# The end of a fused attention and FFN layer: three elementwise steps dealt anew to ScalarE, VectorE and GpSimd

## The chip, the cores and the metric

The kernel runs on one core of a Trainium2 chip. Its time is the device time of one execution in microseconds (us). Before the change the median of three runs is 920.01 us (919.76 to 920.03). A core has five engines with their own instruction streams, which wait for each other through semaphores: TensorE (PE, matmuls; PEld is its weight load), VectorE (DVE), ScalarE (ACT), GpSimd (POOL) and SyncE (SP), which here only issues DMAs. Tiles live in SBUF; TensorE writes its results to PSUM, which has eight banks of 128 x 512 fp32.

## The reference

Two sequences of 512 tokens with 512 features pass through one layer. All is fp32.

```
xn = layernorm(x)                                  # x: 2 x 512 x 512
s  = attention(xn, wq, wk, wv, wo)                 # 32 query heads, 8 key/value heads, window of 128
g  = silu( (silu(xn @ gate) * (xn @ up)) @ down )  # gate, up, down dequantised from ints; inner width 1792
x  = x + s * g
```

The last line is what the change is about. The kernel calls the attention result s `y`. The sum (...) @ down is `acc`, so that the outer silu of `acc` is g.

## The kernel before

The 1024 tokens are eight tiles of 128 rows (`TT = 8`), each 128 x 512. The attention comes first and leaves `y` in SBUF. The FFN (`ffn_block`) then goes through the inner width of 1792 in seven pairs of 128-wide blocks (`PAIRS = 7`). Each fp32 product is done as three passes over a high and a low part (`three_passes`, L36 to L38). For a pair, TensorE forms gate and up for two halves of the tokens in PSUM banks 0 to 3; ScalarE takes the inner silu (L268), VectorE multiplies (L319), ScalarE and GpSimd split the product into its high and low part (L276, L298), and meanwhile VectorE, ScalarE and GpSimd dequantise and split the next weights (L152, L154, L162, L167). The down products of the pair before run in between: `down` writes tile t into PSUM bank 4 + t % 4, six matmuls a tile, and `accumulate` (L323, VectorE) adds it from there to `acc[:, t, :]`.

After the last pair only its eight down tiles are left, and the outer silu, the product with y and the addition of x follow tile by tile:

- TensorE: `down(PAIRS, t, True)` for the eight tiles. Tile t waits until `accumulate` of tile t - 4 has freed its bank.
- VectorE: `accumulate(PAIRS, t)`, and from t = 2 on `join(t - 2)` behind it; then the joins of tiles 6 and 7.
- ScalarE: silu of `acc[:, t, :]` in place, SBUF to SBUF (L290), as soon as tile t is accumulated.
- GpSimd: for tiles 0 to 6, `acc * y` in place (L311), behind the silu.
- VectorE in `join(t)`: `res = acc + res` (L334), where `res` holds x, loaded by one DMA of 2 MB long before (L223). For tile 7 VectorE also does the product with y itself (L330).
- SP: a store of 256 KB for each tile as soon as it is joined (L226), then a wait for all eight.

Each engine runs its own list strictly in order, and the order is written out by hand. Nothing plans it at build time. The queues are fed from these loops, and the semaphores `down_ready`, `acc_done`, `gate_done`, `gated`, `joined` hand a tile from one engine to the next.

Of the kernel before, what the change touches and what calls it, by code (L numbers as in the profile page):

```python
# [9 lines left out]
ALU = mybir.AluOpType  # L10
ACT = mybir.ActivationFunctionType
# [5 lines left out]
TT = TOK // P  # L17
# [9 lines left out]
def wait(eng, sem, count):  # L27

    if isinstance(count, int) and count <= 0:
        return  # L30
    eng.wait_ge(sem, count)
# [138 lines left out]
def ffn_block(nc, sh, fw, x, out):  # L170
# [4 lines left out]
    with ExitStack() as ctx:  # L175
        sb = lambda name, shape, dt=F32: ctx.enter_context(nc.sbuf_tensor(name, shape, dt))
        sem = lambda name: ctx.enter_context(nc.semaphore(name))
# [4 lines left out]
        acc = sb("ffn_acc", [P, TT, HID])  # L182
        res = sb("res", [P, TT, HID])
        ps = sh.ps
        ps_down = ps[:, 4:8, :]
        silu_done = sem("silu_done")
        mid_done = sem("mid_done")
        mid_hi_done = sem("mid_hi_done")
# [3 lines left out]
        res_in = sem("res_in")  # L192
        gate_done = sem("gate_done")
        gated = sem("gated")
        last_gated = sem("last_gated")
        joined = sem("joined")
        stored = sem("stored")
        block = ctx.enter_context(nc.Block())
# [1 line left out]
        def pieces(n, last, e):  # L200

            if last:
                return [(at, *IN_LAST[at]) for at in BESIDE_LAST[e]]
            return [(at, *IN_BODY[at]) for at in BESIDE[e] if not (first(n) and at < EARLY)]

        def first(n):
            return isinstance(n, int) and n == 0

        def over_pairs(eng, body):

            body(0, False)
            with eng.Fori(1, PAIRS - 1) as n:
                body(n, False)
            body(PAIRS - 1, True)

        @block.sync
        def _(sp):
            def body(n, last):
                for e in range(4):
                    for at, kind, ii, ahead in pieces(n, last, e):  # L220
                        fw.load(sp, n, at, kind, ii, n + ahead if ahead else n)
            over_pairs(sp, body)
            sp.dma_start(res[:, :, :], x.rearrange("(t p) h -> p t h", p=P)).then_inc(res_in, 16)  # L223
            for t in range(TT):
                sp.wait_ge(joined, t + 1)
                sp.dma_start(out[t * P:(t + 1) * P, :], res[:, t, :]).then_inc(stored, 16)  # L226
            sp.wait_ge(stored, 16 * TT)

# [34 lines left out]
        @block.scalar  # L263
        def _(act):
            def silu(n, e):
                act.wait_ge(gu_ready, n * 8 + (2 * e + 1))
                wait(act, mid_done, n * 4 + (e - 1))
                act.activation(sil[:, e % 2, :], ps[:, 2 * (e % 2) + GATE, :], ACT.Silu).then_inc(silu_done, 1)  # L268

            def hi_of_mid(n, e):  # L270
                ii, hf = ORDER[e]
                act.wait_ge(mid_done, n * 4 + (e + 1))
                if e < 2 and not first(n):

                    act.wait_ge(down_ready, n * TT - (TT - 4 * (e + 1)))
                act.activation(mid_hi[:, ii, hf * 512:(hf + 1) * 512], mid[:, e % 2, :], ACT.Copy).then_inc(mid_hi_done, 1)  # L276

            def body(n, last):
                for e in range(4):
                    split = pieces(n, last, e)  # L280
                    for at, kind, ii, _ahead in split[:1]:
                        fw.hi(act, n, at, kind, ii)
                    silu(n, e)
                    for at, kind, ii, _ahead in split[1:]:
                        fw.hi(act, n, at, kind, ii)
                    hi_of_mid(n, e)
            over_pairs(act, body)
            for t in range(TT):
                act.wait_ge(acc_done, ZEROED + TT * (PAIRS - 1) + t + 1)
                act.activation(acc[:, t, :], acc[:, t, :], ACT.Silu).then_inc(gate_done, 1)  # L290

        @block.gpsimd
        def _(pool):
            def split_mid(n, e):
                ii, hf = ORDER[e]
                pool.wait_ge(mid_hi_done, n * 4 + (e + 1))
                cols = slice(hf * 512, (hf + 1) * 512)
                pool.tensor_tensor(mid_lo[:, ii, cols], mid[:, e % 2, :], mid_hi[:, ii, cols].bitcast(F32),  # L298
                                   ALU.subtract).then_inc(mid_split, 1)

            def body(n, last):
                for e in range(4):
                    for at, kind, ii, _ahead in pieces(n, last, e):
                        fw.lo(pool, n, at, kind, ii)
                    split_mid(n, e)
            for t in range(0, TT, TT // ZEROED):
                pool.memset(acc[:, t:t + TT // ZEROED, :], 0.0).then_inc(acc_done, 1)
            over_pairs(pool, body)
            for t in range(TT - 1):
                pool.wait_ge(gate_done, t + 1)  # L310
                pool.tensor_tensor(acc[:, t, :], acc[:, t, :], sh.y[:, t, :], ALU.mult).then_inc(gated, 1)  # L311

        @block.vector
        def _(dve):
            def middle(n, e):
                dve.wait_ge(gu_ready, n * 8 + (2 * e + 2))
                dve.wait_ge(silu_done, n * 4 + (e + 1))
                wait(dve, mid_split, n * 4 + (e - 1))
                dve.tensor_tensor(mid[:, e % 2, :], sil[:, e % 2, :], ps[:, 2 * (e % 2) + UP, :], ALU.mult).then_inc(mid_done, 1)  # L319

            def accumulate(after, t):
                dve.wait_ge(down_ready, after * TT + (t + 1 - TT))
                dve.tensor_tensor(acc[:, t, :], ps_down[:, t % 4, :], acc[:, t, :], ALU.add).then_inc(acc_done, 1)  # L323

            def join(t):
                if t == 0:
                    dve.wait_ge(res_in, 16)
                if t == TT - 1:
                    dve.wait_ge(gate_done, TT)
                    dve.tensor_tensor(acc[:, t, :], acc[:, t, :], sh.y[:, t, :], ALU.mult).then_inc(last_gated, 1)  # L330
                    dve.wait_ge(last_gated, 1)
                else:
                    dve.wait_ge(gated, t + 1)
                dve.tensor_tensor(res[:, t, :], acc[:, t, :], res[:, t, :], ALU.add).then_inc(joined, 1)  # L334

            def body(n, last):
                for e in range(4):
                    for at, _kind, _ii, _ahead in pieces(n, last, e):
                        fw.dequantise(dve, n, at)
                    middle(n, e)  # L340
                    if e < 2 and not first(n):
                        for t in range(4 * e, 4 * e + 4):
                            accumulate(n, t)
            dve.wait_ge(acc_done, ZEROED)
            over_pairs(dve, body)
            for t in range(TT):
                accumulate(PAIRS, t)
                if t >= 2:
                    join(t - 2)
            for t in range(TT - 2, TT):  # L350
                join(t)


def attention_block(nc, sh, fw, x, wq, wk, wv, wo, cos_in, sin_in, causal_in, keep_in, ident_in):
# [611 lines left out]
def build(nc, a, out):  # L966
    with ExitStack() as ctx:
        sh = Shared(nc, ctx)
        x = a["L0_attn_x"].rearrange("b s h -> (b s) h")
        fw = FfnWeights(sh, [a[f"L0_ffn_{m}_{v}"] for m in ("gate", "up", "down") for v in "wzs"])  # L970
        attention_block(nc, sh, fw, x, a["L0_attn_wq"], a["L0_attn_wk"], a["L0_attn_wv"], a["L0_attn_wo"],
                        a["rope_cos"], a["rope_sin"], a["causal"], a["keep"], a["ident"])
        ffn_block(nc, sh, fw, x, out.rearrange("b s h -> (b s) h"))
# [34 lines left out]
```

## Time and profile before

| what | value |
| --- | --- |
| median of three runs | 920.01 us |
| the profiled execution's own time | 920.5 us |
| its span, first to last instruction | 918.7 us |
| granted TensorE clock, mean of the span | 0.991 |
| busy: PE, DVE, ACT, POOL | 879.1, 656.0, 449.5, 460.9 us |

The slices of the span show TensorE at work nearly throughout; only in the last of 40 it does less:

```profile
PE   4779999999999999999999999999988999999996
DVE  7867778687777877877777787778645656666656
POOL 3344554555465555446455545644436435435436
PEclk9989999999999999999999999999999999999998
```

Each digit is the busy share of a fortieth of the span in tenths. PEclk is the granted clock in tenths of full speed. All that the change touches lies in the last one, from about 901 us to 918.7 us. The timeline lists instructions in order of time: start, duration, engine, line, operation, what is written from what, and in brackets how long the engine had been idle before and who released it. Where it says x2, two rows are merged and the duration is of both.

### The profile page before, as it was taken

The page shows a single profiled execution, that of the slowest core. Times are in us where ns is not written, and L with a number is a line of the kernel's source. Part 1 is how long each engine was busy: PE and PEld are TensorE (multiplying, and loading weights), DVE is VectorE, ACT ScalarE, POOL GpSimd, SP SyncE. Part 2 cuts the span into 40 slices and gives each one's busy share as a digit, 9 for nine tenths or more (in the row PEclk, how much of TensorE's full clock was granted, in tenths as well). Part 3 has the DMA queues.
Part 4 walks back from the last instruction along what each step waited for, and adds up shares of the span by engine and source line. Part 5 has one row for each costly group of instructions (what it writes and reads, how often), then busy time and mean ns, then how long its engine had stood idle before and what let it go on. Part 6 is the DMA issues. An engine that isn't in the chain of part 4 may idle for free. (4 is left out here: it accounts for less than half of the span.)

```text
span 918.7 us, 14390 instructions
## 1 busy us (share of the span) xinstructions
PE 879.1 (96%) x4384; PEld 741.6 (81%) x4384; DVE 656.0 (71%) x1069; ACT 449.5 (49%) x1241; POOL 460.9 (50%) x358
## 2 busy tenths in 40 slices
PE   4779999999999999999999999999988999999996
PEld 3668888888888888888888888888766888888885
DVE  7867778687777877877777787778645656666656
ACT  3345565655556566555656656564633223223223
POOL 3344554555465555446455545644436435435436
PEclk9989999999999999999999999999999999999998
DMA  8010110101011011101101100112107565446442
GB/s 242 10 57 24 36 43 28 35 26 44 23 34 46 23 34 36 33 23 45 35 23 45 34 23 23 23 37 68 35 1 200 132 184 160 108 144 171 136 162 92
DMA packets 84443, 61.43 MB, mean 67 GB/s; under 512 B 3648, under 2 KB 71616, under 8 KB 84416
## 3 DMA queue, kind: packets, MB, share of 16 engines
q1 hardware_dynamic: 83696, 59.98, 22.9%
q10 hardware_dynamic: 720, 1.11, 0.3%
q8 instruction: 14, 0.23, 0.1%
q14 instruction: 13, 0.11, 0.0%
HBM read 58.98 MB, written 2.10 MB: 66 GB/s over the span
## 5 line engine op out<-in xcount | busy, mean ns | idle before, releaser
L36 PE MATMUL ps<-xt_hi,w_lo 128*128 128x512 f32 x608 | 239.6, 394 | 9.4 <-DVE work L867 3.8
L37 PE MATMUL ps<-xt_lo,w_hi 128*128 128x512 f32 x608 | 237.7, 391 | 0.0
L38 PE MATMUL ps<-xt_hi,w_hi 128*128 128x512 f32 x608 | 237.3, 390 | 0.0
L768 POOL TENSOR_TENSOR q_lo<-work,q_hi 128x512 fp32r<-128x512 f32 x64 | 82.8, 1293 | 173.7 <-ACT q_hi L659 173.7
L773 POOL TENSOR_TENSOR pt_lo<-kept,pt_hi 128x512 fp32r<-128x512 f32 x112 | 142.8, 1293 | 32.0 <-ACT pt_hi L680 32.0
L36 PEld LDWEIGHTS ps<-xt_hi,w_lo 128*128 128x128 f32 x608 | 114.8, 189 | 34.3 <-issue 9.5
L38 PEld LDWEIGHTS ps<-xt_hi,w_hi 128*128 128x128 f32 x608 | 114.4, 188 | 24.5
L37 PEld LDWEIGHTS ps<-xt_lo,w_hi 128*128 128x128 f32 x608 | 114.8, 189 | 21.3
L669 ACT ACTIVATE probs<-ps,neg_max 128x128 f32<-128x128 f32 x256 | 90.7, 366 | 58.2 <-DVE neg_max L880 58.2
L680 ACT ACTIVATE pt_hi<-kept 128x512 fp32r<-128x512 f32 x112 | 69.2, 633 | 67.7 <-DVE kept L890 67.7
L36 PE MATMUL ps<-wo_hi,o_lo 128*128 (+1 forms) x256 | 99.8, 390 | 2.5 <-issue 2.5
L38 PE MATMUL ps<-wo_hi,o_hi 128*128 (+1 forms) x256 | 99.6, 389 | 0.0
L37 PE MATMUL ps<-wo_lo,o_hi 128*128 (+1 forms) x256 | 99.6, 389 | 0.0
L675 ACT ACTIVATE probs<-probs,inv 128x128 f32<-128x128 f32 x256 | 81.6, 390 | 17.1 <-DVE inv L884 17.1
L167 POOL TENSOR_TENSOR w_lo<-work,w_hi 128x512 fp32r<-128x512 f32 x42 | 57.2, 1366 | 58.9 <-ACT w_hi L162 58.9
L659 ACT ACTIVATE q_hi<-work 128x512 fp32r<-128x512 f32 x64 | 40.5, 632 | 93.5 <-DVE work L867 93.5
L890 DVE TENSOR_TENSOR kept<-ps,keep_sb 128x512 f32<-128x512 f32 x112 | 72.6, 684 | 16.8 <-PE ps L562 16.8
L896 DVE TENSOR_TENSOR o_lo<-ps,o_hi 128x512 fp32r<-128x512 f32 x64 | 44.3, 692 | 53.8 <-ACT o_hi L684 53.8
L298 POOL TENSOR_TENSOR mid_lo<-mid,mid_hi 128x512 fp32r<-128x512 f32 x28 | 43.7, 1561 | 67.4 <-ACT mid_hi L276 67.4
L36 PE MATMUL ps<-k_hi,q_lo 128*128 128x256 f32 (+1 forms) x256 | 76.5, 299 | 0.0
L486 POOL TENSOR_TENSOR w_lo<-work,w_hi 128x512 fp32r<-128x512 f32 x48 | 61.6, 1292 | 24.9 <-ACT w_hi L481 24.9
L37 PE MATMUL ps<-k_lo,q_hi 128*128 128x256 f32 (+1 forms) x256 | 72.1, 282 | 0.0
(80 smaller groups left out, 1720.8 us busy)
## 6 DMA issues: line engine op xcount, KB each, us to landing
work<-L_attn_wq SPq DMA_DIRECT2D x32, 256.0 KB, 2.8
work<-L_attn_wo SPq DMA_DIRECT2D x32, 256.0 KB, 2.7
work<-L_ffn_gate_w SPq DMA_DIRECT2D x14, 256.0 KB, 3.8
work<-L_ffn_gate_z SPq DMA_DIRECT2D x14, 256.0 KB, 4.7
work<-L_ffn_gate_s SPq DMA_DIRECT2D x14, 256.0 KB, 5.7
work<-L_ffn_up_w SPq DMA_DIRECT2D x14, 256.0 KB, 4.1
work<-L_ffn_up_z SPq DMA_DIRECT2D x14, 256.0 KB, 4.6
work<-L_ffn_up_s SPq DMA_DIRECT2D x14, 256.0 KB, 4.9
```

Source lines behind the costliest of these rows:

```text
L36: pe.matmul(out, stat[1], mov[0], start=first, stop=False)
L37: pe.matmul(out, stat[0], mov[1], start=False, stop=False)
L38: return pe.matmul(out, stat[0], mov[0], start=False, stop=last)
L167: pool.tensor_tensor(lo, self.sh.dq(at % Shared.DQ), hi.bitcast(F32), ALU.subtract).then_inc(self.sh.w_split, 1)
L486: pool.tensor_tensor(lo, raw[p % RING][:, :], hi.bitcast(F32), ALU.subtract).then_inc(w_split, 1)
L669: act.activation(probs[:, h, :], ps_score[:, h, 1, :], ACT.Exp, bias=neg_max[:, h:h + 1], accum_out=total[:, h:h + 1]).then_inc(exp_done, 1)
L675: act.activation(probs[:, h, :], probs[:, h, :], ACT.Copy, scale=inv[:, h:h + 1]).then_inc(probs_ready, 1)
L680: act.activation(pt_hi[:, w, :], kept[:, w, :], ACT.Copy).then_inc(pt_hi_done, 1)
L768: pool.tensor_tensor(lo, roped[:, (5 * b + i) % 2, :], hi.bitcast(F32), ALU.subtract).then_inc(rope_split, 1)
L773: pool.tensor_tensor(pt_lo[:, w, :], kept[:, w, :], pt_hi[:, w, :].bitcast(F32), ALU.subtract).then_inc(pt_split, 1)
L890: dve.tensor_tensor(kept[:, w, :].rearrange("p (h c) -> p h c", h=GQ), ps_pt.rearrange("p (h c) -> p h c", h=GQ), keep[:, w, :].unsqueeze( ...
L896: dve.tensor_tensor(o_lo[:, j % 2, :, :], ps_o.rearrange("p (h c) -> p h c", h=GQ), o_hi[:, j % 2, :, :].bitcast(F32), ALU.subtract).then_ ...
```

## The change

In the tail behind the last pair, the outer silu no longer goes back into `acc` in SBUF but into PSUM, into bank t % 4 (`gate_of`), one of the four that gate and up used before. VectorE multiplies it from there by y and writes the product into `acc` (`gate`, tile by tile, one tile behind `accumulate`). GpSimd no longer multiplies; it adds x for tiles 0 to 6 (`res = acc + res`) and signals `joined`. Tile 7 is added by VectorE, which signals `last_joined`. ScalarE gets a wait from t = 4 on, until the product of tile t - 4 has freed its bank. The first add on GpSimd and the last on VectorE wait for x.

```diff
+        gate_of = lambda t: ps[:, t % 4, :]
...
             for t in range(TT):
-                sp.wait_ge(joined, t + 1)
+                if t < TT - 1:
+                    sp.wait_ge(joined, t + 1)
+                else:
+                    sp.wait_ge(last_joined, 1)
...
                 act.wait_ge(acc_done, ZEROED + TT * (PAIRS - 1) + t + 1)
-                act.activation(acc[:, t, :], acc[:, t, :], ACT.Silu).then_inc(gate_done, 1)
+                wait(act, gated, t - 3)
+                act.activation(gate_of(t), acc[:, t, :], ACT.Silu).then_inc(gate_done, 1)
...
             for t in range(TT - 1):
-                pool.wait_ge(gate_done, t + 1)
-                pool.tensor_tensor(acc[:, t, :], acc[:, t, :], sh.y[:, t, :], ALU.mult).then_inc(gated, 1)
+                if t == 0:
+                    pool.wait_ge(res_in, 16)
+                pool.wait_ge(gated, t + 1)
+                pool.tensor_tensor(res[:, t, :], acc[:, t, :], res[:, t, :], ALU.add).then_inc(joined, 1)
...
-            def join(t):
-                if t == 0:
-                    dve.wait_ge(res_in, 16)
-                if t == TT - 1:
-                    dve.wait_ge(gate_done, TT)
-                    dve.tensor_tensor(acc[:, t, :], acc[:, t, :], sh.y[:, t, :], ALU.mult).then_inc(last_gated, 1)
-                    dve.wait_ge(last_gated, 1)
-                else:
-                    dve.wait_ge(gated, t + 1)
-                dve.tensor_tensor(res[:, t, :], acc[:, t, :], res[:, t, :], ALU.add).then_inc(joined, 1)
+            def gate(t):
+                dve.wait_ge(gate_done, t + 1)
+                dve.tensor_tensor(acc[:, t, :], gate_of(t), sh.y[:, t, :], ALU.mult).then_inc(gated, 1)
...
                 accumulate(PAIRS, t)
-                if t >= 2:
-                    join(t - 2)
-            for t in range(TT - 2, TT):
-                join(t)
+                if t >= 1:
+                    gate(t - 1)
+            gate(TT - 1)
+            dve.wait_ge(res_in, 16)
+            dve.wait_ge(gated, TT)
+            dve.tensor_tensor(res[:, TT - 1, :], acc[:, TT - 1, :], res[:, TT - 1, :], ALU.add).then_inc(last_joined, 1)
```

VectorE's list at the end of the program, before. L323 is `accumulate`, L334 the addition of x, L330 the product of tile 7; the semaphores that a row waits for stand in brackets:

```order
L319 TENSOR_TENSOR mid<-sil,ps 128x512 [waits mid_split,silu_done,gu_ready]
L323 TENSOR_TENSOR ffn_acc<-ps,ffn_acc 128x512 [waits down_ready] x3
L334 TENSOR_TENSOR res<-ffn_acc,res 128x512 [waits gated,res_in]
L323 TENSOR_TENSOR ffn_acc<-ps,ffn_acc 128x512 [waits down_ready]
L334 TENSOR_TENSOR res<-ffn_acc,res 128x512 [waits gated]
...
L334 TENSOR_TENSOR res<-ffn_acc,res 128x512 [waits gated] x2
L330 TENSOR_TENSOR ffn_acc<-ffn_acc,y 128x512 [waits gate_done]
L334 TENSOR_TENSOR res<-ffn_acc,res 128x512 [waits last_gated]
```

VectorE's list at the same place, in the changed kernel, whose lines are numbered anew: L331 is `accumulate`, L335 the product with y, L354 the addition of x for tile 7:

```order
L327 TENSOR_TENSOR mid<-sil,ps 128x512 [waits mid_split,silu_done,gu_ready]
L331 TENSOR_TENSOR ffn_acc<-ps,ffn_acc 128x512 [waits down_ready] x2
L335 TENSOR_TENSOR ffn_acc<-ps,y 128x512 [waits gate_done]
L331 TENSOR_TENSOR ffn_acc<-ps,ffn_acc 128x512 [waits down_ready]
L335 TENSOR_TENSOR ffn_acc<-ps,y 128x512 [waits gate_done]
...
L331 TENSOR_TENSOR ffn_acc<-ps,ffn_acc 128x512 [waits down_ready]
L335 TENSOR_TENSOR ffn_acc<-ps,y 128x512 [waits gate_done] x2
L354 TENSOR_TENSOR res<-ffn_acc,res 128x512 [waits gated,res_in]
```

Between the accumulations now stand products, which read one operand from PSUM, in place of additions, which read both from SBUF; the first stands one accumulation earlier. VectorE had 17 operations in the tail (eight accumulations, eight additions, one product) and has 17 again (eight accumulations, one addition, eight products).

GpSimd's last rows before, and then in the changed kernel:

```order
L298 TENSOR_TENSOR mid_lo<-mid,mid_hi 128x512 [waits mid_hi_done]
L311 TENSOR_TENSOR ffn_acc<-ffn_acc,y 128x512 [waits gate_done] x7
L175 UNCONDITIONAL_BRANCH
```

```order
L304 TENSOR_TENSOR mid_lo<-mid,mid_hi 128x512 [waits mid_hi_done]
L319 TENSOR_TENSOR res<-ffn_acc,res 128x512 [waits gated,res_in]
L319 TENSOR_TENSOR res<-ffn_acc,res 128x512 [waits gated] x6
L175 UNCONDITIONAL_BRANCH
```

GpSimd has seven operations of the same shape as before, but they now stand behind VectorE's product and not behind ScalarE's silu.

## Rows read from the trace of the kernel before

**Rows 1.** The chain that ended last, two pieces: start us, us, what

```profile
905.88 0.60 DVE ffn_acc L323
906.49 1.10 DVE res L334
```

**Rows 2.** Timeline of TensorE: the last matmul of tile 0 and of tile 7

```profile
900.82 0.39 PE L38 MATMUL ps<-w_hi,mid_hi 128*128 128x512 f32 x1
...
910.34 0.39 PE L38 MATMUL ps<-w_hi,mid_hi 128*128 128x512 f32 x1
```

**Rows 3.** Timeline of VectorE in the tail

```profile
901.25 0.69 DVE L323 TENSOR_TENSOR ffn_acc<-ps,ffn_acc 128x512 f32<-128x512 f32 x1 [0.67 <-PE ps L38]
...
903.97 0.69 DVE L323 TENSOR_TENSOR ffn_acc<-ps,ffn_acc 128x512 f32<-128x512 f32 x1 [0.67 <-PE ps L38]
904.58 1.31 DVE L334 TENSOR_TENSOR res<-ffn_acc,res 128x512 f32<-128x512 f32 x1
905.81 0.68 DVE L323 TENSOR_TENSOR ffn_acc<-ps,ffn_acc 128x512 f32<-128x512 f32 x1
...
908.12 1.18 DVE L334 TENSOR_TENSOR res<-ffn_acc,res 128x512 f32<-128x512 f32 x1
...
911.52 1.15 DVE L334 TENSOR_TENSOR res<-ffn_acc,res 128x512 f32<-128x512 f32 x1
...
914.87 0.68 DVE L330 TENSOR_TENSOR ffn_acc<-ffn_acc,y 128x512 f32<-128x512 f32 x1
915.58 0.69 DVE L334 TENSOR_TENSOR res<-ffn_acc,res 128x512 f32<-128x512 f32 x1
```

**Rows 4.** Timeline of ScalarE in the tail, first silu

```profile
901.98 0.63 ACT L290 ACTIVATE ffn_acc<-ffn_acc 128x512 f32<-128x512 f32 x1 [0.73 <-DVE ffn_acc L323]
```

**Rows 5.** Timeline of GpSimd in the tail

```profile
902.68 1.29 POOL L311 TENSOR_TENSOR ffn_acc<-ffn_acc,y 128x512 f32<-128x512 f32 x1
...
905.40 1.64 POOL L311 TENSOR_TENSOR ffn_acc<-ffn_acc,y 128x512 f32<-128x512 f32 x1
907.23 1.52 POOL L311 TENSOR_TENSOR ffn_acc<-ffn_acc,y 128x512 f32<-128x512 f32 x1 [0.19 <-ACT ffn_acc L290]
...
910.64 1.48 POOL L311 TENSOR_TENSOR ffn_acc<-ffn_acc,y 128x512 f32<-128x512 f32 x1 [0.19 <-ACT ffn_acc L290]
912.34 1.46 POOL L311 TENSOR_TENSOR ffn_acc<-ffn_acc,y 128x512 f32<-128x512 f32 x1 [0.22 <-ACT ffn_acc L290]
```

**Rows 6.** SP: the last three stores, and the landing of those around 914.37

```profile
914.37 0.93 SPq L226 DMA_DIRECT2D out<-res  x2
916.30 0.33 SPq L226 DMA_DIRECT2D out<-res  x1
DMA to landing us min/median/max: 2.0/2.1/2.2
```

**Rows 7.** Stores and load of x by line: landing; engines and DMA in one stretch

```profile
DMA to landing us min/median/max: 2.0/2.0/2.2
L223 SPq DMA_DIRECT2D res<-L_attn_x x1: 434/434/434, 876.8 to 876.8; - x1
DMA to landing us min/median/max: 10.6/10.6/10.6
915.00:916.00 1.00, 0.00 (x0) 0.00 (x0) 0.96 (x2) 0.00 (x0) 0.00 (x0) 0.50 0.81 301
```

**Rows 8.** Groups by line and shape: names, shapes, count | busy us, mean ns

```profile
L865 DVE TENSOR_TENSOR ps<-ps,cos 128x512 f32<-128x512 f32 x80 | 56.0, 700 | 2.8
L867 DVE TENSOR_TENSOR work<-ps,work 128x512 f32<-128x512 f32 x80 | 55.4, 692 | 2.7
L154 DVE TENSOR_TENSOR work<-work 128x512 f32<-128x512 f32 x42 | 49.4, 1176 | 1.4
L298 POOL TENSOR_TENSOR mid_lo<-mid,mid_hi 128x512 fp32r<-128x512 f32 x28 | 43.7, 1561 | 67.4 <-ACT mid_hi L276 67.4
```

**Rows 9.** Timeline of GpSimd elsewhere: two operations back to back

```profile
602.57 2.56 POOL L486 TENSOR_TENSOR wo_lo<-work,wo_hi 128x512 f32 x2 [1.77 <-ACT wo_hi L481]
```

More of the change, by code:

```diff
@@ L194, in ffn_block @@
         gated = sem("gated")
-        last_gated = sem("last_gated")
+        last_joined = sem("last_joined")
         joined = sem("joined")
```

## The prediction

> **What bounds the kernel now.** I read the slices of the span first: TensorE is busy throughout and idle only in the last one, so the change can act only on that tail. Then the chain of waits. The reader is to see that it leaves TensorE shortly before 904.58 us and from there runs through VectorE alone to 916.27: an addition of x (L334), an accumulation (L323), the next addition, and so on, at 0.60 + 1.10 = 1.70 us a tile; the first addition and the last stand in VectorE's timeline too [rows 1, 3]. Third, TensorE's timeline. It is not slowed by this: the last matmul of tile 0 starts at 900.82 and that of tile 7 at 910.34, so a tile takes 9.52 / 7 = 1.36 us, and the last ends at 910.34 + 0.39 = 910.73 [rows 2]. VectorE is thus 0.34 us a tile slower than what feeds it, from the third tile on, and finishes 916.27 - 910.73 = 5.54 us behind TensorE.
>
> Why are VectorE's additions slow? Its timeline shows the accumulations at 0.68 to 0.69 us and the additions at 1.15 to 1.31, though the shapes are equal, and the last addition, with GpSimd done, at 0.69 [rows 3]. GpSimd's timeline beside it explains the difference [rows 5]. Its product that starts at 907.23 ends at 908.75; the addition that starts at 908.12 ends at 909.30, 0.55 later. The one from 910.64 ends at 912.12; the addition from 911.52 ends at 912.67, again 0.55 later. So an addition, whose operands both lie in SBUF, ends 0.55 us after the GpSimd operation that it met. GpSimd pays as well: 1.46 to 1.64 us where 1.29 was paid beside an accumulation alone (902.68) [rows 5]. The accumulation from 905.81 keeps its 0.68 us beside a GpSimd product that runs from 905.40 to 907.04 [rows 3, 5]: with one operand from PSUM it doesn't wait. That is the base of what follows.
>
> **The change part by part.** All times are on the clock of the profiled execution; accumulation t can start at A(t) = 901.25 + 1.36 t, as the first and the third do [rows 3].
>
> Silu into PSUM: eight of 0.63 us, starting 0.73 us after A(t) [rows 3, 4]. No row shows ScalarE writing to PSUM. The nearest are VectorE's: 0.700 us into PSUM against 0.692 into SBUF [rows 8]. I take 0.63; from both sides 0.5 to 0.8. It is hidden: silu t ends at A(t) + 1.36, and VectorE gets to product t at A(t) + 1.97 (next step), so 0.5 us more would cost nothing. Without that cover, what it adds delays the product. The new wait on the product of tile t - 4 was met about three tiles earlier; nothing is queued behind it but further silus.
>
> Products on VectorE: eight, one operand from PSUM and one from SBUF like the accumulation, so 0.68 us and 0.61 from its predecessor's start to its own (903.97 to 904.58 [rows 3]). Bounds: 0.68, and 1.31 if it is held like an addition. I take the accumulation's, as it has the same operand places. VectorE then needs 0.61 + 0.61 = 1.22 us a tile, below 1.36: it waits for TensorE again, and accumulation 7 starts at A(7) = 910.77 where it was at 912.59 before. Product t stands behind accumulation t + 1 and starts at A(t) + 1.36 + 0.61: for tile 6 at 911.38, to 912.06.
>
> Additions on GpSimd: seven. 0.07 us from a release to the start (silu 0, from 901.98 + 0.63 = 902.61 to 902.68 [rows 4, 5]), then 1.29. No row shows VectorE releasing GpSimd; I take the same 0.07, with 0.03 (VectorE releasing itself, 914.87 + 0.68 = 915.55 to 915.58 [rows 3]) and 0.2 as ends. The price itself lies between 1.26 (two back to back take 2.56, their starts being 1.26 or so apart [rows 9]) and 1.56 [rows 8]; I take 1.29, since the only VectorE operations beside are accumulations and products. At 1.29 + 0.07 GpSimd just keeps the rhythm of 1.36. Addition 6 runs from 912.13 to 913.42.
>
> Tail of tile 7: silu 7 ends at 910.77 + 0.73 + 0.63 = 912.13, product 7 runs from about 912.18 to 912.86, and the addition of x is queued at 912.89. Both operands lie in SBUF and GpSimd is in addition 6, so it ends 0.55 after that: 913.42 + 0.55 = 913.97. Without the hold it would be 912.89 + 0.69 = 913.58, the lower end. Before, it ended at 916.27. Gain 2.30 us.
>
> Stores: each issue follows its addition by 0.03 us and a store lands in 2.0, at most 2.2 us [rows 6, 7]. The last two come 0.55 us apart (913.45 and 914.00), where before they were 1.33 apart; the earlier pair with such a gap, two issues within 0.93 us from 914.37 on, has the longest landing of all, 2.2 [rows 6]. I add 0.15, ends 0 and 0.9. The load of x is over at 876.8 + 0.4 + 10.6 = 887.8 [rows 7], so GpSimd's wait for it is free.
>
> Sum: 916.27 - 913.97 = 2.30 less 0.15 makes 2.15 us. The span goes from 918.7 to 916.5, the profiled execution's time from 920.5 to 918.35. That execution was 0.49 above the median of the runs, 920.01; on that scale the forecast is 917.8.
>
> **The rivals.**
>
> A: GpSimd becomes the bound. Any price over 1.36 a tile accumulates over seven. For: it has 1.46 to 1.64 in this tail before [rows 5], 1.56 as the mean of L298 [rows 8]. Against: those ran beside VectorE operations with both operands in SBUF (L154 at 1.176 [rows 8]), of which only the last is left. First addition at 903.97 (A(0) + 2.72); at 1.46 a tile the seventh ends at 903.97 + 7 x 1.46 = 914.19, tile 7 at 914.74: gain 1.5, 918.5. At 1.56 it ends at 914.89, tile 7 at 915.44: gain 0.8, 919.2.
>
> B: the last addition is not held, since it meets GpSimd differently: 913.58, gain 2.5 to 2.7, 917.3 to 917.5. For it only GpSimd starting sooner; five additions before were all held.
>
> C: the product is held just as the addition was, because y lies in SBUF and GpSimd now reads two operands there the whole time. Then the rhythm stays 0.60 + 1.10 = 1.70 from 903.97 on, accumulation 7 stays at 912.59, product 6 ends at 914.34, GpSimd's addition 6 runs from 914.41 to 915.7 or, delayed in its turn, to 916.2, and tile 7 ends at 916.3 to 916.8: slower by 0 to 0.5. At the longest hold seen (rhythm 0.60 + 1.30 = 1.90) accumulation 7 starts at 903.97 + 5 x 1.90 = 913.47, product 6 ends at 915.38, addition 6 at 916.74 to 917.25, tile 7 at 917.3 to 917.8: slower by 1.0 to 1.5, with the stores' 0.15 up to 921.7. It decides as soon as a product takes over 1.1. Against it stands the accumulation beside GpSimd, 0.68 [rows 3]. The Trainium skill, page "Perfetto Trace Analysis", section "Optimizing Scalar/DVE Operations", speaks for C: it says that GpSimd and VectorE share an SBUF read port, so shifting work between the two may not help. By that sentence alone the tail would stay at 1.70 a tile; the trace agrees with it for additions and not for accumulations.
>
> D: the stores become the bound. 256 KB each 1.36 us are 193 GB/s; the stretch from 915 to 916 moved 301 [rows 7], so they should fit. If not, the last lands some 0.9 later: 918.6.
>
> **How the numbers follow.** Forecast 0.72 (917.4 to 918.3), A 0.10, B 0.09, C 0.06, D 0.03. A difference of 0.2%, 1.84 us, is about what a measurement of this kernel can tell from no change, so "faster" means below 918.17. The forecast lies 0.4 us under that: I give nine tenths of it to faster, all of B, little of A and none of C and D, together 0.74. C seldom passes 921.85: slower 0.02. The rest, 0.24, is the same. The range goes from 917.2 (B with a quicker hand-off) to 919.0 (most of A, all of D); C and the upper end of A are left out.
>
> **What would show it.** In the profile after: VectorE's products at 0.68 to 0.69 us beside GpSimd, with idle time before each accumulation put down to TensorE; accumulation 7 at A(7), that is right behind TensorE's last matmul; GpSimd's additions at 1.29 to 1.30 and 1.36 apart; the last addition on VectorE longer than 1.0 us and ending 0.55 after GpSimd's last; 3.2 us from TensorE's end to the last addition's, against 5.54 now. Wrong is the forecast if products take over 1 us (C), if GpSimd's starts drift apart (A), or if the time from the last addition to the end of the span grows beyond 2.43 + 0.3 us (D).

## The result

The changed kernel took 918.10 us (median of 18 runs, 916.23 to 918.90), the kernel before, measured beside it, 919.82 (18 runs). The ratio is 0.998, with a 95% interval of 0.9973 to 0.9986: 1.3 to 2.5 us faster. A second measurement, later and beside other runs (`after_again` below), gave 917.73 (7 runs) against 920.31 (18 runs), ratio 0.9968, interval 0.9957 to 0.998. Forecast were 917.8 and a gain of 2.15, which lies in both intervals.

| what | before | after |
| --- | --- | --- |
| the profiled execution's own time | 920.5 us | 917.94 us |
| its span | 918.7 us | 916.1 us |
| end of TensorE's last matmul | 910.73 us | 910.35 us |
| from there to the end of the last addition | 5.54 us | 3.21 us |
| from there to the end of the span | 7.97 us | 5.75 us |
| busy: PE, DVE, ACT, POOL | 879.1, 656.0, 449.5, 460.9 us | 882.0, 653.8, 449.0, 459.8 us |

The span is 2.6 us shorter, but 0.38 of that lies ahead of the tail, where TensorE's last matmul came earlier in this execution. The tail itself, counted from that matmul's end, is 7.97 - 5.75 = 2.22 us shorter. I count from there in what follows, because the point moves from trace to trace (by up to 1.2 us over nine traces, below), while the tail behind it was the same in both traces of the changed kernel (5.75 and 5.80 us).

The chain of waits of the changed kernel, its last pieces (start us, us, what):

```profile
910.12 0.24 PE ps L38
910.39 0.70 DVE ffn_acc L331
911.11 0.61 ACT ps L296
911.75 0.70 DVE ffn_acc L335
912.54 1.02 DVE res L354
```

It stays on TensorE until 910.36. Before, it had left it for VectorE just ahead of 904.58 and run through additions and accumulations until 916.27, at 1.70 us a tile [rows 1, 3]. What follows TensorE's end now is one pass over tile 7: accumulation, silu, product, addition. The last piece, 1.02 us, holds a wait for GpSimd that the chain doesn't name (the rows below, and `e4_last_product_psum`).

VectorE's timeline in the changed kernel:

```profile
900.87 0.69 DVE L331 TENSOR_TENSOR ffn_acc<-ps,ffn_acc 128x512 f32<-128x512 f32 x1 [0.67 <-PE ps L38]
902.23 0.69 DVE L331 TENSOR_TENSOR ffn_acc<-ps,ffn_acc 128x512 f32<-128x512 f32 x1 [0.67 <-PE ps L38]
902.83 0.68 DVE L335 TENSOR_TENSOR ffn_acc<-ps,y 128x512 f32<-128x512 f32 x1
903.59 0.69 DVE L331 TENSOR_TENSOR ffn_acc<-ps,ffn_acc 128x512 f32<-128x512 f32 x1
904.20 0.68 DVE L335 TENSOR_TENSOR ffn_acc<-ps,y 128x512 f32<-128x512 f32 x1
...
910.39 0.69 DVE L331 TENSOR_TENSOR ffn_acc<-ps,ffn_acc 128x512 f32<-128x512 f32 x1
911.00 1.44 DVE L335 TENSOR_TENSOR ffn_acc<-ps,y 128x512 f32<-128x512 f32 x2
912.54 1.02 DVE L354 TENSOR_TENSOR res<-ffn_acc,res 128x512 f32<-128x512 f32 x1
```

Accumulations start 1.36 us apart from 900.87 to 910.39 (9.52 / 7), TensorE's rhythm. The products between them take 0.68 us each, where the additions in the same place took 1.15 to 1.31 [rows 3]. Accumulation 7 starts 0.04 us behind TensorE's last matmul. Only the last addition, the one VectorE operation of the tail with both operands in SBUF, is still long: 1.02.

GpSimd, ScalarE and SP in the changed kernel (a row with x2 is two operations merged):

```profile
903.66 1.30 POOL L319 TENSOR_TENSOR res<-ffn_acc,res 128x512 f32<-128x512 f32 x1 [1.43 <-DVE ffn_acc L335]
904.96 2.65 POOL L319 TENSOR_TENSOR res<-ffn_acc,res 128x512 f32<-128x512 f32 x2
906.32 2.65 POOL L319 TENSOR_TENSOR res<-ffn_acc,res 128x512 f32<-128x512 f32 x2
911.75 1.26 POOL L319 TENSOR_TENSOR res<-ffn_acc,res 128x512 f32<-128x512 f32 x1
901.59 0.60 ACT L296 ACTIVATE ps<-ffn_acc 128x512 f32<-128x512 f32 x1 [0.73 <-DVE ffn_acc L331]
913.04 0.33 SPq L231 DMA_DIRECT2D out<-res  x1
913.59 0.33 SPq L231 DMA_DIRECT2D out<-res  x1
```

GpSimd's additions take 1.26 to 1.30 us and keep the rhythm of 1.36 from the second on (904.96, 906.32), against 1.46 to 1.64 for its products before [rows 5]. The last ends at 911.75 + 1.26 = 913.01, and VectorE's last addition ends at 912.54 + 1.02 = 913.56, 0.55 us behind it.

### The profile page after: what moved, and what is told of

Same layout as the page of the kernel before. It is cut to its first block and busy times, and to the rows that moved or that the text cites. A ratio compares the mean times of both kernels' runs of the same rounds, so it can differ in the third digit from the quotient of the medians.

```text
span 916.1 us, 14395 instructions
## 1 busy us (share of the span) xinstructions
PE 882.0 (96%) x4384; PEld 744.1 (81%) x4384; DVE 653.8 (71%) x1069; ACT 449.0 (49%) x1241; POOL 459.8 (50%) x358
```

## The experiments

Each is told by the same two distances, both from the end of TensorE's last matmul (its row's start and 0.39 us): to the end of the last addition, on whichever engine, and to the end of the span.

| kernel | last matmul's start | to the last addition's end | to the span's end | ratio to before (95%) |
| --- | --- | --- | --- | --- |
| before | 910.34 | 5.54 | 7.97 | 1 |
| after | 909.96 | 3.21 | 5.75 | 0.998 (0.9973 to 0.9986) |
| `after_again` | 910.51 | 3.22 | 5.80 | 0.9968 (0.9957 to 0.998) |
| `e1_silu_in_sbuf` | 909.52 | 6.97 | 9.49 | 1.0019 (1.001 to 1.0029) |
| `e2_no_pool_product` | 909.89 | 3.26 | 5.72 | 0.9969 (0.996 to 0.9979) |
| `e3_product_later` | 909.76 | 4.44 | 7.55 | 0.9992 (0.9982 to 1.0002) |
| `e5_pool_memset` | 910.76 | 3.26 | 5.65 | a single run |
| `e4_last_product_psum` | 909.81 | 2.89 | 5.80 | 0.9968 (0.9956 to 0.998) |
| `e6_last_store_act` | 909.66 | 2.89 | 5.75 | 0.9977 (0.9968 to 0.9986) |

My theory was that a VectorE operation with two SBUF operands waits for GpSimd's running operation, and that the silu in PSUM frees the product from this. The main rival was that the gain comes from the new deal of the steps and the shorter way of a tile through the engines, wherever the silu lies.

**Undoing the PSUM part alone: `e1_silu_in_sbuf`.**

```diff
-                act.activation(gate_of(t), acc[:, t, :], ACT.Silu).then_inc(gate_done, 1)
+                act.activation(acc[:, t, :], acc[:, t, :], ACT.Silu).then_inc(gate_done, 1)
...
-                dve.tensor_tensor(acc[:, t, :], gate_of(t), sh.y[:, t, :], ALU.mult).then_inc(gated, 1)
+                dve.tensor_tensor(acc[:, t, :], acc[:, t, :], sh.y[:, t, :], ALU.mult).then_inc(gated, 1)
```

> The changed kernel with one thing undone: the silu goes back into acc in SBUF, so VectorE's product reads both operands from SBUF. Who does what, and in which order, stays as changed. Theory (the product is quick only because one operand comes from PSUM; a VectorE operation with two SBUF operands waits until GpSimd's running operation ends): from tile 1 on each product ends about 0.55 us after GpSimd's addition of the tile before, its rows read 1.2 to 1.5 us, the rhythm becomes 1.29 + 0.55 + 0.07 = 1.91 us a tile, accumulation 7 starts about 2.7 us behind TensorE's last matmul and the last addition ends 7.0 us behind it (3.2 in the changed kernel, 5.5 before): about 921.3 us, slower than before by some 1.5. Rival (the new deal and the shorter chain make the gain, wherever the silu lies): products 0.68 us, 3.2 to 3.3 us, about 918.1.

Measured: 921.8 us against 920.16, slower than the kernel before, ratio 1.0019 (1.001 to 1.0029). VectorE's and GpSimd's timelines of this run:

```profile
902.40 0.68 DVE L335 TENSOR_TENSOR ffn_acc<-ffn_acc,y 128x512 f32<-128x512 f32 x1
903.76 1.32 DVE L335 TENSOR_TENSOR ffn_acc<-ffn_acc,y 128x512 f32<-128x512 f32 x1
905.60 1.40 DVE L335 TENSOR_TENSOR ffn_acc<-ffn_acc,y 128x512 f32<-128x512 f32 x1
907.52 1.40 DVE L335 TENSOR_TENSOR ffn_acc<-ffn_acc,y 128x512 f32<-128x512 f32 x1
...
915.32 1.56 DVE L354 TENSOR_TENSOR res<-ffn_acc,res 128x512 f32<-128x512 f32 x1
903.23 1.30 POOL L319 TENSOR_TENSOR res<-ffn_acc,res 128x512 f32<-128x512 f32 x1 [1.44 <-DVE ffn_acc L335]
905.15 1.29 POOL L319 TENSOR_TENSOR res<-ffn_acc,res 128x512 f32<-128x512 f32 x1 [0.62 <-DVE ffn_acc L335]
907.07 1.29 POOL L319 TENSOR_TENSOR res<-ffn_acc,res 128x512 f32<-128x512 f32 x1 [0.63 <-DVE ffn_acc L335]
```

Product 0, with GpSimd still idle, takes 0.68 us. Product 1 starts at 903.76, beside the addition of tile 0 that ends at 904.53, and ends at 905.08, 0.55 later; product 2 ends at 907.00, 0.56 behind the addition that ends at 906.44. GpSimd can start the next addition only then, and so the two engines take turns: 1.92 us from 905.60 to 907.52. The deal and the order of the changed kernel, without PSUM, are thus worse than the kernel before: 1.52 us more to the end of the span. The rival falls.

**Taking GpSimd away: `e2_no_pool_product`.** The kernel before without GpSimd's product with y, so that the additions follow the silu directly:

```diff
-            for t in range(TT - 1):
-                pool.wait_ge(gate_done, t + 1)
-                pool.tensor_tensor(acc[:, t, :], acc[:, t, :], sh.y[:, t, :], ALU.mult).then_inc(gated, 1)
...
-                    dve.wait_ge(gated, t + 1)
+                    dve.wait_ge(gate_done, t + 1)
```

> The kernel before, with GpSimd's product with y left out for tiles 0 to 6 (VectorE's additions follow the silu directly); nothing else differs, the silu and both operands of the addition stay in SBUF. Theory (the additions were slow because GpSimd ran beside them): additions at 0.68 to 0.69 us, VectorE back in TensorE's rhythm of 1.36 us, the last addition ends 3.3 us behind TensorE's last matmul in place of 5.5: about 917.6 us. Rival (the additions are slow by themselves, because they write in place on res while stores read it, or because both operands lie in SBUF): they stay at 1.07 to 1.31 us, 5.2 to 5.5 us, about 919.8.

Measured: 917.35 against 920.16, ratio 0.9969 (0.996 to 0.9979). VectorE:

```profile
904.13 0.68 DVE L331 TENSOR_TENSOR res<-ffn_acc,res 128x512 f32<-128x512 f32 x1
904.88 0.69 DVE L320 TENSOR_TENSOR ffn_acc<-ps,ffn_acc 128x512 f32<-128x512 f32 x1
905.49 0.68 DVE L331 TENSOR_TENSOR res<-ffn_acc,res 128x512 f32<-128x512 f32 x1
```

The same additions, same operands, same stores behind them, at 0.68 us and in the rhythm of 1.36. They were not slow by themselves.

**Only writing: `e5_pool_memset`.** GpSimd keeps an operation beside the additions of tiles 0 to 5, but one that reads nothing (here too the product is left out):

```diff
                 pool.wait_ge(gate_done, t + 1)
-                pool.tensor_tensor(acc[:, t, :], acc[:, t, :], sh.y[:, t, :], ALU.mult).then_inc(gated, 1)
+                wait(pool, gated, t)
+                pool.memset(sil[:, :, :], 0.0).then_inc(gated, 1)
```

> The kernel before, with GpSimd's product for tiles 0 to 6 replaced by a memset of 128x1024 zeros into a tile that is free by then (about 0.95 us, it writes SBUF and reads nothing); the product with y is left out for these tiles. It lies beside VectorE's additions for part of their time. If any GpSimd operation holds the addition up: additions at 0.9 to 1.1 us, rhythm over 1.4. If only a GpSimd operation that reads SBUF does: additions at 0.68 to 0.69 us, rhythm 1.36, the last addition about 3.3 us behind TensorE's last matmul.

Measured, in a single run: 918.66 us. VectorE's additions and GpSimd's memsets:

```profile
905.00 0.68 DVE L335 TENSOR_TENSOR res<-ffn_acc,res 128x512 f32<-128x512 f32 x1
906.36 0.68 DVE L335 TENSOR_TENSOR res<-ffn_acc,res 128x512 f32<-128x512 f32 x1
904.44 0.95 POOL L312 MEMSET sil<- 128x1024 f32 x1 [0.40 <-ACT ffn_acc L290]
905.80 0.95 POOL L312 MEMSET sil<- 128x1024 f32 x1 [0.41 <-ACT ffn_acc L290]
```

The addition from 905.00 lies beside a memset until 905.39 and ends at 905.68 all the same, and so do the next five; a hold would have ended it near 905.94. So it is not GpSimd's being busy, nor its writing, that holds the addition up. That it is the reading is what this leaves; a memset also differs from a tensor_tensor in kind, and a GpSimd operation that reads a single operand was not tried. The Trainium skill, page "SBUF — State Buffer", section "Who interferes with whom", says that a VectorE instruction with two SBUF inputs contends with a GpSimd instruction that reads SBUF and not with one that only writes it; this run and `e1_silu_in_sbuf` agree (0.68 beside a memset, 1.32 to 1.40 beside an addition).

**Undoing the order alone: `e3_product_later`.**

```diff
-                if t >= 1:
-                    gate(t - 1)
-            gate(TT - 1)
+                if t >= 2:
+                    gate(t - 2)
+            for t in range(TT - 2, TT):
+                gate(t)
```

> The changed kernel with the product on VectorE two accumulations behind, as the addition was before, and not one. Theory (GpSimd's last addition waits for product 6, and the end waits for GpSimd): product 6 starts 0.61 us later, behind product 5; GpSimd's addition 5 is still running when product 6 is done, the last addition on VectorE takes the port between GpSimd's last two, and GpSimd's addition 6 ends some 4.4 us behind TensorE's last matmul, which sets the last stores: about 1.2 to 1.5 us more than the changed kernel, 919.5. Rival (VectorE has time to spare, so the place of the product doesn't matter): 3.2 to 3.3 us, 918.1.

Measured: 919.33 against 920.16, ratio 0.9992 (0.9982 to 1.0002): by its times it can't be told from the kernel before. In its trace, VectorE's last three products and its last addition, GpSimd's last two additions and the last two stores:

```profile
910.80 1.88 DVE L335 TENSOR_TENSOR ffn_acc<-ps,y 128x512 f32<-128x512 f32 x3
912.78 0.69 DVE L355 TENSOR_TENSOR res<-ffn_acc,res 128x512 f32<-128x512 f32 x1
911.56 1.26 POOL L319 TENSOR_TENSOR res<-ffn_acc,res 128x512 f32<-128x512 f32 x1
912.78 1.81 POOL L319 TENSOR_TENSOR res<-ffn_acc,res 128x512 f32<-128x512 f32 x1
914.62 0.81 SPq L231 DMA_DIRECT2D out<-res  x2
```

As the theory said, VectorE's addition gets through between GpSimd's last two (0.69 us), GpSimd's last is held in turn (1.81 where 1.26 is its own time) and ends at 914.59, 4.44 behind TensorE's end, and both last stores wait for that. So VectorE's products are quick here too (three in 1.88 us), and yet 7.55 - 5.75 = 1.80 us of the 2.22 are lost. Product 5 now comes behind accumulation 7, from 910.80 on, so GpSimd's last addition starts 2.63 us behind TensorE's end and not 1.40, and the last addition of all ends 4.44 - 3.21 = 1.23 us later. The other 0.57 come behind the last addition, where both stores are now issued within 0.81 us. Both parts are needed, the operand in PSUM and the earlier place.

**Once more: `after_again`.**

> The changed kernel once more, for a second measurement and a second trace beside the next two. By the tail of its first trace (last addition 3.2 us behind TensorE's last matmul, 5.5 before) it should be 2.2 to 2.3 us faster than before. If the tail in its first trace was a chance, it shows here: additions on GpSimd apart by more than 1.36 us, or a last addition at another distance than 3.2 us from TensorE's end. If only the place of TensorE's end in the span differs, the spread of the runs comes from ahead of the tail.

Measured: 917.73 against 920.31. In its trace the distances are 3.22 and 5.80 us, as in the first, though TensorE ends 0.55 us later in the span. Over the nine traces the last matmul starts between 909.52 and 910.76, with the same program ahead of the tail. That spread is half as large as the gain. The two measured gains, 1.72 and 2.58, have intervals that overlap, so no difference in the tail is needed to explain theirs; where in the span the spread arises, I did not follow up.

**The last addition: `e4_last_product_psum` and `e6_last_store_act`.** Is its 1.02 us the wait for GpSimd? Tile 7's product goes to PSUM in place:

```diff
-                dve.tensor_tensor(acc[:, t, :], gate_of(t), sh.y[:, t, :], ALU.mult).then_inc(gated, 1)
+                product = acc[:, t, :] if t < TT - 1 else gate_of(t)
+                dve.tensor_tensor(product, gate_of(t), sh.y[:, t, :], ALU.mult).then_inc(gated, 1)
...
-            dve.tensor_tensor(res[:, TT - 1, :], acc[:, TT - 1, :], res[:, TT - 1, :], ALU.add).then_inc(last_joined, 1)
+            dve.tensor_tensor(res[:, TT - 1, :], gate_of(TT - 1), res[:, TT - 1, :], ALU.add).then_inc(last_joined, 1)
```

> The changed kernel with tile 7's product written to PSUM in place, so that VectorE's last addition reads one operand from PSUM and one from SBUF. Theory (the last addition is 1.02 us long because it waits for GpSimd's last addition): 0.69 us, starting where it did, so it ends 2.9 us behind TensorE's last matmul in place of 3.2, 0.33 us earlier; the last store follows it by 0.03 us unless SP is still issuing the store of tile 6, so 0.15 to 0.33 us are gained at the end, 0.02 to 0.04%. Rival (its length is that of its place, first after the wait on two semaphores, and not of the port): still about 1.0 us, nothing gained.

In the second kernel ScalarE issues tile 7's store as well:

```diff
-                if t < TT - 1:
-                    sp.wait_ge(joined, t + 1)
-                else:
-                    sp.wait_ge(last_joined, 1)
...
+            act.wait_ge(last_joined, 1)
+            act.dma_start(out[(TT - 1) * P:TT * P, :], res[:, TT - 1, :]).then_inc(stored, 16)
```

> As e4_last_product_psum, and tile 7's store is issued by ScalarE, which is idle by then, and not by SP behind tile 6's. Theory: the last issue then follows the last addition whatever SP does, so the whole 0.33 us come through to the end, if the two last stores do not slow each other. Rival (the two stores, issued 0.2 us apart, share the DMA engines): the landing of the later grows by as much, and the span ends where e4_last_product_psum ends.

Measured: 917.60 and 918.22 against 920.31; neither can be told from `after_again` (917.73) as faster. VectorE's last two operations in `e4_last_product_psum`, SP's last two issues, and the second of them by itself:

```profile
911.59 0.70 DVE L336 TENSOR_TENSOR ps<-ps,y 128x512 f32<-128x512 f32 x1
912.40 0.69 DVE L355 TENSOR_TENSOR res<-ps,res 128x512 f32<-128x512 f32 x1
...
912.90 0.81 SPq L231 DMA_DIRECT2D out<-res  x2
913.27 0.43 SPq L231 DMA_DIRECT2D out<-res  x1
```

The landing of that store, by its line:

```profile
DMA to landing us min/median/max: 2.3/2.3/2.3
```

In `e6_last_store_act`, SP's issue of tile 6's store, the store that ScalarE issues, and the latter's landing, by its line:

```profile
912.75 0.33 SPq L228 DMA_DIRECT2D out<-res  x1
L295 ACTq DMA_DIRECT2D out<-res x1: 346/346/346, 913.0 to 913.0; - x1
DMA to landing us min/median/max: 2.5/2.5/2.5
```

The addition is at 0.69 us and ends 2.89 us behind TensorE's end: its former length came from its two SBUF operands beside GpSimd's addition. But the end of the span stays where it was, 5.80 and 5.75. In the first kernel SP issues tile 7's store only at 913.27, 0.18 us after the addition's end at 913.09, and the store then lands in 2.3 us; in the second it is issued at 913.0, right behind the addition, and lands in 2.5. The stores of tiles 6 and 7 now come 0.2 to 0.4 us apart, and what the addition gains their landing takes back (2.0 is usual [rows 7]). The rival of `e6_last_store_act` holds. The busy share of the DMA engines shows why, from 910 to 917 us in forty slices, first in `after_again`, then in `e6_last_store_act`:

```profile
DMA  0079991001999800039994000699999992000000
DMA  9300089981002999600049999999300000000000
```

A store alone keeps the DMA engines busy for four or five slices of 0.175 us, and then they pause. The last two stores follow each other without a pause, in the changed kernel already. So the end of the span hangs on tile 6's store. Within the 0.1 us to which the span is given, it comes 3.06 us behind that store's issue in the changed kernel (913.04 to 916.1), and 3.11, 3.10 and 3.05 us in `after_again`, `e4_last_product_psum` and `e6_last_store_act`, though tile 7's store was issued 0.55, 0.55, 0.37 and 0.23 us behind tile 6's. Tile 6's store waits for GpSimd's last addition, and making VectorE's last addition quicker can't move it. No version here beats the changed kernel beyond its noise.

## Why the prediction was right, and where it missed

- What bounds: VectorE's additions held up by GpSimd. Shown by `e2_no_pool_product` (GpSimd's operation gone, hold gone); in `e5_pool_memset` (GpSimd busy but not reading) the hold is gone too.
- Products at 0.68 us and VectorE back in TensorE's rhythm: 0.68 and 1.36 in the trace. The sign named for it showed only in part: the rows put idle time down to TensorE before the first two accumulations, and before the third there is a gap of 0.08 us (903.51 to 903.59) with no releaser named. Rival C, that the product is held, is what `e1_silu_in_sbuf` does: 1.92 us a tile and slower than before, just above that rival's upper end (1.90). What the Trainium skill says for it, on the page "Perfetto Trace Analysis" in the section "Optimizing Scalar/DVE Operations", that the two share a read port and shifting work between them may not help, holds for that kernel, where both of the product's operands lie in SBUF, and not for the changed one.
- GpSimd's additions at 1.29 us, just within the rhythm: 1.26 to 1.30, starts 1.36 apart from the second on. Rival A fell.
- The last addition held to 0.55 us behind GpSimd's last: 0.55. Rival B fell. The forecast distance behind TensorE's end was 3.24 us, the trace has 3.21.
- The stores, forecast to cost 0.15 us more: from the last addition's end to the end of the span 2.54 us, against 2.43 before, so 0.11. Rival D had the right place with the wrong price: the last two stores already run into each other in the changed kernel, which costs it about 0.1 us, and they are what stands in the way of anything more, as `e4_last_product_psum` and `e6_last_store_act` showed.
- What missed: the silu into PSUM takes 0.60 us, not 0.63; I had taken VectorE's rows as the nearest, which pointed the other way. GpSimd's first release by VectorE cost 0.15 us (product 0 ends at 903.51, GpSimd starts at 903.66), not 0.07, and VectorE's last addition started 0.10 us behind its product (912.44 to 912.54), not 0.03. All three lie under cover: the silu under accumulation t + 1, the others under GpSimd's rhythm and its last addition. The prediction gave every silu 0.5 us of cover; tile 7's has no accumulation behind it (product 7 starts 0.04 us behind the silu's end, 911.71 to 911.75), and it is covered only by the wait for GpSimd's last addition.
- The total: forecast 2.15, in the trace's tail 2.22, measured 1.72 and 2.58. (The forecast time should have read 917.9: 920.01 - 2.15 = 917.86.) That the gain would be clear of 0.2% (1.84 us) was given 0.74. The first measurement lies just below that, with an interval on both sides of it (1.3 to 2.5), the second above. The tail came out as forecast in both traces, so what separates the two gains need be no more than the spread of the times, to which the forecast gave too little room.

## What to carry to other kernels

When VectorE and GpSimd work side by side, look at where each VectorE operand lies: with one of two in PSUM it ran at 0.68 us beside GpSimd, with both in SBUF it ended 0.55 us after the addition or product that GpSimd was already at. Where a free PSUM bank is at hand, having the producer (here ScalarE, which paid nothing for it) write there frees the operation from this wait. And in a tail, place the operation that releases the slowest engine's last piece first: the right operand without the right order kept only 0.42 of the 2.22 us in the trace.

## What was not expected of the hardware

ScalarE's silu from SBUF into PSUM took 0.602 us (eight rows) where the one from SBUF into SBUF took 0.632. Two stores of 256 KB issued 0.2 to 0.4 us apart landed in up to 2.3 and 2.5 us, one alone in 2.0. And the hold works both ways, for nearly the whole of an operation. A VectorE addition ended 0.55 us behind the GpSimd operation that it met, where it takes 0.69 by itself. In turn a GpSimd product ended 1.13 to 1.15 us behind the VectorE addition that it met (in the kernel before 904.58 + 1.31 = 905.89 to 907.04, and 912.67 to 913.80 [rows 3, 5]), where it takes 1.29 by itself. Either way that is the operation's own time less 0.14 to 0.16 us. In `e3_product_later` GpSimd's last addition, which took 1.81 us, ended 1.12 us behind VectorE's, where 1.26 is its own time.
